# Layer 0's last stage: one share weighed on VectorE with its addition, ScalarE's weighing and first root moved ahead of the second norm

## What was changed

Share 0 is no longer weighed on ScalarE: VectorE multiplies it by its weight and adds it to `total` in one instruction per tile (five of 128x256 a group, where one addition of 128x1280 stood). ScalarE weighs share 1 alone. In each round ScalarE now does, in this order: the second norm's root of group k-2, the first norm of group k-1, the weighing of group k+1 in one run, the first norm's root of group k, the second norm of group k-2, and then the copies and relus of group k-2 with nothing between them.

```diff
             def weigh(t):
                 act.wait_ge(share_in[t // J], 32)
-                for k in range(2):
-                    act.activation(share[:, k, t, :], share[:, k, t, :], ACT.Copy,
-                                   scale=r.weight[:, k, t:t + 1]).then_inc(weighed, 1)
+                act.activation(share[:, 1, t, :], share[:, 1, t, :], ACT.Copy,
+                               scale=r.weight[:, 1, t:t + 1]).then_inc(weighed, 1)
...
                     norm_b.root(act, k - 2)
                 if within(k - 1):
                     first_norm(k - 1)
+                for t in tiles_of(k + 1):
+                    weigh(t)
+                if within(k):
+                    norm_a.root(act, k)
                 if within(k - 2):
                     second_norm(k - 2)
                 for j in range(J):
-                    if within(k + 1):
-                        weigh((k + 1) * J + j)
                     if within(k - 2):
                         columns_of((k - 2) * J + j)
                         if j > 0:
                             hidden((k - 2) * J + j - 1)
-                    if j == 1 and within(k):
-                        norm_a.root(act, k)
...
         def _(vec):
-            def add_share(g, k, done):
-                vec.wait_ge(weighed, (g + 1) * 2 * J)
-                vec.tensor_tensor(total[:, rows_of(g), :], total[:, rows_of(g), :], share[:, k, rows_of(g), :],
-                                  ALU.add).then_inc(done, 1)
-                vec.wait_ge(done, g + 1)
+            def add_first(g):
+                vec.wait_ge(share_in[g], 32)
+                for t in tiles_of(g):
+                    vec.scalar_tensor_tensor(out=total[:, t, :], in0=share[:, 0, t, :], scalar=r.weight[:, 0, t:t + 1],
+                                             in1=total[:, t, :], op0=ALU.mult, op1=ALU.add).then_inc(halved, 1)
+
+            def add_second(g):
+                vec.wait_ge(weighed, g * J + J)
+                vec.wait_ge(halved, g * J + J)
+                vec.tensor_tensor(total[:, rows_of(g), :], total[:, rows_of(g), :], share[:, 1, rows_of(g), :],
+                                  ALU.add).then_inc(summed, 1)
+                vec.wait_ge(summed, g + 1)
...
                 if within(k):
                     vec.wait_ge(rows_in[k], 16)
-                    add_share(k, 0, halved)
+                    add_first(k)
                 if within(k - 2):
                     norm_b.scales_of(vec, k - 2)
                 if within(k):
-                    add_share(k, 1, summed)
+                    add_second(k)
                     norm_a.moments_of(vec, k, lambda j: total[:, k * J + j, :])
```

## The program it belongs to

```python
# _L0_ffn_ref, its end
sel = jnp.take_along_axis(expert_out, topk_idx[:, :, :, None], axis=2)
moe = jnp.sum(topk_w[..., None] * sel, axis=2)
y = x + moe
mu = jnp.mean(y, axis=-1, keepdims=True)
var = jnp.var(y, axis=-1, keepdims=True)
return (y - mu) / jnp.sqrt(var + EPS) * gamma + beta
...
# _L1_gnn_ref, its start (embeddings: the normalised running features)
h1 = jax.nn.relu(embeddings @ Wp1.T + bp1)
```

## Where the time went without the edit

| what | value |
|---|---|
| median of 3 runs | 3045.71 us (3044.98 to 3048.08) |
| the profiled execution | 3047.57 us, span 3045.8 us |
| mean granted TensorE clock | 0.811 of full speed |
| VectorE busy over the whole span | 1834.3 us (60%) |
| ScalarE busy over the whole span | 526.6 us (17%) |
| TensorE busy over the whole span | 2212.3 us (73%) |
| last stage of layer 0, ScalarE's first to last instruction | 971.42 to 1073.62 us |

### Its profile

The page is one execution under the profiler, slowest core; times in us unless marked ns, Lnnn a source line. Parts: engine busy times, 40 slices in busy tenths (PEclk is TensorE's granted clock), DMA queues, the critical chain, the costliest instruction groups (busy, mean ns, idle before and its releaser), DMA issues. The chain is left out here.

```text
span 3045.8 us, 46148 instructions
## 1 busy us (share of the span) xinstructions
PE 2212.3 (73%) x13671; PEld 1722.4 (57%) x13671; DVE 1834.3 (60%) x3916; ACT 526.6 (17%) x1371; POOL 1879.4 (62%) x1945
## 2 busy tenths in 40 slices
PE   5547777557995544267666899999659999977484
PEld 3224455346995322134334788888448888866374
DVE  4546666463123645455554888878588888857534
ACT  3002111132223612011013000000220000005121
POOL 1777777633552067777774777777547777762374
PEclk8776888757998677565557999999879999987687
DMA  6666666625435266666664566666436666652246
GB/s 213 213 226 216 222 210 213 192 89 165 155 117 175 95 205 224 216 216 221 211 215 143 193 228 215 225 214 221 129 123 224 225 215 214 223 183 75 84 131 203
DMA packets 225372, 569.33 MB, mean 187 GB/s; under 512 B 52070, under 2 KB 118278, under 8 KB 225286
## 3 DMA queue, kind: packets, MB, share of 16 engines
q0 software_dynamic: 91968, 251.26, 28.5%
q1 hardware_dynamic: 130038, 313.78, 28.3%
q10 hardware_dynamic: 3280, 3.28, 0.3%
HBM read 304.01 MB, written 264.15 MB: 187 GB/s over the span
## 5 line engine op out<-in xcount | busy, mean ns | idle before, releaser
L835 DVE SCALAR_TENSOR_TENSOR walk_state<-walk_state,walk_mark,walk_ring 128x256 f32<-128x256 f32 x1568 | 758.4, 484 | 434.7 <-DMA walk_ring<-support,walk_idx 148.5
L802 POOL DMA_INDIRECT walk_ring<-a,walk_idx x736 | 718.0, 976 | 225.6 <-issue 150.2
L682 PE MATMUL bank<-graph_parts,walk_pick_hot 128*128 128x256 bf16 x7200 | 805.6, 273 | 0.0
L682 PEld LDWEIGHTS bank<-graph_parts,walk_pick_hot 128*128 128x128 bf16 x7200 | 702.1, 98 | 96.2 <-issue 7.6
L802 POOL DMA_INDIRECT walk_ring<-h,walk_idx x416 | 404.6, 973 | 245.7 <-DVE walk_state L847 118.0
L802 POOL DMA_INDIRECT walk_ring<-support,walk_idx x416 | 406.5, 977 | 187.1 <-issue 96.6
L659 DVE TENSOR_TENSOR walk_pick_hot<-bank,walk_node 128x3200 bf16<-128x3200 f32 x100 | 348.4, 3484 | 2.9 <-PE bank L667 2.9
L2009 DVE TENSOR_TENSOR experts_result<-bank,experts_down_b 128x256 f32<-128x256 f32 x120 | 51.0, 425 | 285.8 <-PE bank L1956 285.8
L1936 PE MATMUL bank<-experts_cols,experts_up_w 128*128 128x128 f32 x1472 | 193.7, 284 | 24.2 <-SPq L1896 14.6
L1936 PEld LDWEIGHTS bank<-experts_cols,experts_up_w 128*128 128x128 f32 x1472 | 182.2, 200 | 26.4 <-issue 23.7
L1956 PE MATMUL bank<-experts_down_w,experts_hidden 128*128 128x256 f32 x736 | 183.2, 387 | 0.0
(11 more groups left out here) (405 smaller groups left out, 2964.2 us busy)
## 6 DMA issues: line engine op xcount, KB each, us to landing
state<-walk_state SPq DMA_DIRECT2D x128, 896.0 KB
state<-walk_state SPq DMA_DIRECT2D x128, 768.0 KB
walk_mix_cols<-z_cols SPq DMA_DIRECT2D x20, 640.0 KB, 6.7
walk_ring<-a,walk_idx POOLq DMA_INDIRECT x736
experts_up_w<-in_L_ffn_w SPq DMA_DIRECT2D x18, 512.0 KB, 7.6
experts_down_w<-in_L_ffn_w SPq DMA_DIRECT2D x18, 512.0 KB, 5.7
walk_ring<-support,walk_idx POOLq DMA_INDIRECT x416
walk_ring<-h,walk_idx POOLq DMA_INDIRECT x416
```

What stands on the lines that cost most here:

```text
L682: last = pe.matmul(self.picked_bank(s), self.hot[:, s, t, :], self.parts[:, t, part, :], start=(t == 0 and part == 0), stop=(t == NT - 1 a ...
L802: pool.indirect_dma_start(ring[:, j, :], None, table[:, :], bass.IndirectOffsetOnAxis(idx[:, h, j:j + 1], 0)).then_inc(arrived[j], 16)
L835: vec.scalar_tensor_tensor(out=state[:, j, :], in0=state[:, (j - 1) % RING, :], scalar=mark[:, h, j:j + 1], in1=row, op0=join, op1=merge). ...
```

## Expected

ScalarE's program order was taken to set the pace where the change acts. Delays of 3.1, 2.55 and 2.55 us less savings of 0.3 and 2.3 gave 5.6 us later: 3051.3 us, range 3048.3 to 3054.4.

## On the chip

The edit hardly moved the run time (+0.24%).

The changed kernel takes 1.0024 of the time of the kernel before, 95% interval 1.0016 to 1.0032: 7.3 us more (4.9 to 9.7), 3053.0 us on the scale of the 3045.71 us above. The plain medians of the 11 executions on each side are 3056.5 and 3047.01 us.

What follows compares the result with a forecast made beforehand.

Steps and rivals of the forecast that it cites:

- Rounds 0 and 1: First rounds of the stage: VectorE's 2.07 us wait for weighed shares goes, fused addition costs more; net gain about 0.9 us.
- Round 2: Group 0's second norm waits for VectorE's work before the early root, starting near 1003.4 instead of 1000.26: 3.1 us later.
- Rounds 3 and 4: From a root to the next second norm, VectorE's scales, addition and moments take about 5.2 us, not 2.65: 2.55 more each.
- The loops: ScalarE's five-tile loops, freed of weighings: group 0 saves perhaps 0.3 us, group 1 falls from 14.9 to about 12.6, saving 2.3.
- groups 2 to 4 would stay: Loops of groups 2 to 4: they carry no weighings, so their length was to stay unchanged.
- The way to the other side: TensorE runs warmer without weighings between matmuls; groups 0 to 2 each save about 2 us more: 3045.7 us, not slower.
- The sum: Whole stage: 3.1 + 2.55 - 0.3 + 2.55 - 2.3 = 5.6 us later, everything behind moving too: 3051.3 us.

## Review

### Why the prediction was right, and which of its terms was off

Some words first. In each round, one pass over k in the diff, ScalarE takes a root, runs the first norm of one group and the second norm of the group before it, whose output TensorE is waiting for, and then alternates with TensorE through the five tiles of that group. A loop here runs from a second norm's start to the next root, a gap from such a root to the next second norm. The stage starts with VectorE's first addition in it. The root that was moved belongs to the first norm of the group two ahead.

**The main cause.** The loss is 7.3 us (4.9 to 9.7), and the cause that the runs show is the early root: ScalarE, which runs its instructions in order, waits for VectorE's sums and variance of the group two ahead before it starts the norm that TensorE is idle for. That makes TensorE's work on group 0 start 3.15 us later and adds 2.48 us of idle in each of two later rounds, 8.1 us that repeat to 0.01 us in three traces of the changed kernel, less some 3.5 us by which the loops were shorter on the means of the traces. With the root put behind the norm, and the rest of the change kept, 5.0 of the 8.1 us went, and the kernel lost 4.9 us where the changed kernel lost 10.4 beside the same runs. With root and weighing both back in their old places, and only the fused addition kept, the time was 0.6 us above that of the kernel before (2.7 below to 3.7 above). The Trainium skill, page "TensorE: Matmul & The Clock Gate", section "Architectural detail: the array is 16× 32×32, not 1× 128×128", says that ScalarE's queue is strictly first in, first out; the trace agrees, with a norm whose inputs were there at 996.96 us and which started at 1001.37, behind the weighing and the waiting root.

**Rounds 0 and 1, a gain of 0.9 us: right.** With VectorE weighing one share itself, the second norm's first root came at 29.44 us from the stage's start instead of 30.30, 0.86 us earlier. VectorE's fused addition took 2.07 us a group, where 2.1 was forecast from another stage of the same kernel.

**Round 2, the second norm 3.1 us later: right.** It was 3.15 us.

**Rounds 3 and 4, 2.55 us more each between a root and the next norm: right.** It was 2.48 (5.13 for 2.65). With the root put behind the norm, the norm of group 0 came 2.0 us earlier and the two gaps fell to 4.64 and 2.64 us. With the weighing put back among the copies instead, and the root left ahead, nothing was gained: the norm of group 0 came at 36.11 us and the gaps were 5.13 and 5.13 us, as in the changed kernel, and the kernel took 11.6 us (7.3 to 15.8) more than the kernel before. So the root binds, and the 2.1 us of weighing hide in its wait; they cost only once the root is out of the way.

**The loops, 0.3 us saved in group 0 and 2.3 in group 1: the mis-sized terms.** The prediction read one trace, in which group 0's loop took 12.69 us and group 1's 14.87, and took the second as a property of group 1's weighing. In a second trace of the same kernel they were 14.73 and 13.22. Which loop is long goes with the clock granted to TensorE (0.59 in the long one each time), not with the group. On means, groups 0 and 1 saved 1.5 and 1.9 us (13.7 to 12.2, and 14.0 to 12.1), 3.4 together where 2.6 were forecast. That groups 2 to 4 would stay was right of their sum, 38.3 us on either side's mean, and not of each: group 2's loop fell from 12.93 to 12.04 us, and group 3's took 13.03 to 13.20 us in all four traces with the root ahead of the norm and 11.96 to 12.22 in the four others. So that loop's length goes with the root's place and not with chance; why is not shown.

**The way to the other side, TensorE at a higher clock without the weighings, and each of groups 0 to 2 saving 2 us more: a small part of it came.** Beyond the 0.3 and 2.3 us of the sum the three loops saved 1.7 us on means (4.3 in all, 0.9 of it in group 2, which had no weighings before either), where 6 were asked for. The delay of 8.1 us was not given back.

**The sum.** 5.6 us were forecast, 3051.3 us. The ratio gives 3053.0 us, in the range of 3048.3 to 3054.4; the plain median of 3056.5 lies 2.1 us above the range, beside runs of the kernel before that were themselves 1.3 us higher. The interval reaches across 0.2% (6.1 us), near which the forecast had put the time. The stage explains 4.6 us of the loss on the means of its traces and 6.2 on the first trace of each kernel; the rest, up to some 3 us of the 7.3, was not located. So the mechanism and the delays came out of the forecast's working, but that the whole time lies so near to it is partly luck: the loops saved more than forecast, and something that the forecast does not have made up for it.

### What to carry to other kernels

In a software-pipelined round, an in-order engine should do first what the engine that paces the loop is idle for; a small instruction for a later group, placed ahead of it because it is cheap, costs what is left of the wait for its own inputs. Before moving an instruction earlier, look up when its input is ready, not how long it runs: this root takes 0.3 us, and ScalarE stood waiting for its input for 1.7 and 2.2 us in two of the three rounds. And taking work away from beside a binding wait gains nothing; it only makes the wait longer (3.71 us for 1.72 when the weighing was taken out).

### What was not expected of the hardware

A longer idle of TensorE did not make the burst behind it slower. In the three traces of the changed kernel the six loops behind 6.08 or 6.09 us of idle took 11.80 to 12.38 us, and the three behind 3.60 us took 13.03 to 13.20; in the first of the traces the granted clocks were 0.70 and 0.71 behind the longer idle and 0.64 behind the shorter. The Trainium skill, page "TensorE: Matmul & The Clock Gate", Part 1, says that the number of matmuls at the lower level varies from run to run of one kernel; the traces agree: in group 0 of the unaltered kernel the clock rose during the second product in one execution and during the fourth in another, and the five loops took 64.67 us in the first and 67.50 in the other. This spread is more than half of what was to be measured in the stage (4.6 us), so for a stage with short bursts the parts that do not hang on TensorE's clock are the ones to compare between single traces.
